# Small inputs in one transfer, shorter chains of small operations, and fewer identity products in a conditional residual network

**Trace summary.** One profiled execution on the slowest core, in us unless ns is written; L12 is line 12 of the kernel. 1 busy time (PEld: TensorE's weight loads), 2 busy tenths in 40 slices (PEclk: granted clock), 3 DMA queues, 4 the chain that ended last, 5 costly groups with the idle time before them and its releaser, 6 DMA issues.

```text
span 290.5 us, 4913 instructions
## 1 busy us (share of the span) xinstructions
PE 284.2 (98%) x1555; PEld 232.8 (80%) x1555; DVE 174.5 (60%) x294; ACT 132.7 (46%) x235; POOL 50.8 (17%) x64
## 2 busy tenths in 40 slices
PE   8999999999999999999999999999999999999994
PEld 3698888887888888888888878888788888888783
DVE  5999999968986553335433464957276453342342
ACT  2789878437755444234442354542153433232232
POOL 0201000049997000000000000000699000000000
PEclk9999999999999999999999999999999999999999
DMA  6965232224415434432343332122755424500003
GB/s 157 399 228 177 87 104 63 84 68 132 138 39 184 125 131 144 128 106 83 120 147 128 116 126 66 59 88 76 210 171 192 153 71 144 181 2 1 0 2 144
DMA packets 22220, 34.69 MB, mean 119 GB/s; under 512 B 3700, under 2 KB 12020, under 8 KB 22196
## 3 DMA queue, kind: packets, MB, share of 16 engines
q1 hardware_dynamic: 21092, 34.04, 36.4%
q10 hardware_dynamic: 1104, 0.35, 0.5%
HBM read 32.29 MB, written 2.10 MB: 118 GB/s over the span
## 4 chain that ended last, share of the span: by engine, by line
PE 94%; DMA 3%; SPq 1%; issue 0%; DVE 0%; DVEq 0%
PE ps L365 27%; PE ps L366 26%; PE ps L367 26%; PE ps L510 4%; DMA y<-x_dram 3%; PE ps L393 3%; PE ps L571 2%; PE ps L537 2%; PE ps L562 1%; PE ps L471 1%; PE ps L446 1%; PE ps L618 0%; PE ps L592 0%; PE ps L591 0%; PE ps L483 0%; PE ps L482 0%
## 5 line engine op out<-in xcount | busy, mean ns | idle before, releaser
L365 PE MATMUL ps<-y_hi,wgu_hi 128*128 128x512 f32 x176 | 69.0, 392 | 0.2
L366 PE MATMUL ps<-y_lo,wgu_hi 128*128 128x512 f32 x176 | 68.8, 391 | 0.0
L367 PE MATMUL ps<-y_hi,wgu_lo 128*128 128x512 f32 x176 | 68.5, 389 | 0.0
L1159 DVE TENSOR_TENSOR act<-silu_g,ps 128x512 f32<-128x512 f32 x22 | 15.1, 686 | 59.3 <-PE ps L510 48.4
L688 ACT ACTIVATE act_hi<-act 128x512 fp32r<-128x512 f32 x22 | 13.9, 633 | 63.6 <-DVE act L1159 63.6
L367 PEld LDWEIGHTS ps<-y_hi,wgu_lo 128*128 128x128 f32 x176 | 33.1, 188 | 7.1
L365 PEld LDWEIGHTS ps<-y_hi,wgu_hi 128*128 128x128 f32 x176 | 33.0, 188 | 7.0 <-issue 0.9
L366 PEld LDWEIGHTS ps<-y_lo,wgu_hi 128*128 128x128 f32 x176 | 33.1, 188 | 5.9
L365 PE MATMUL ps<-act_hi,wd_hi 128*128 128x512 f32 x88 | 34.9, 397 | 0.0
L366 PE MATMUL ps<-act_lo,wd_hi 128*128 128x512 f32 x88 | 34.5, 392 | 0.0
L367 PE MATMUL ps<-act_hi,wd_lo 128*128 128x512 f32 x88 | 34.3, 390 | 0.0
(11 more groups left out here) (158 smaller groups left out, 462.0 us busy)
## 6 DMA issues: line engine op xcount, KB each, us to landing
wgu<-wgu_dram SPq DMA_DIRECT2D x22, 512.0 KB, 3.3
blr<-bgu_dram SPq DMA_DIRECT2D x88, 64.0 KB
wd<-wd_dram SPq DMA_DIRECT2D x22, 256.0 KB, 3.7
y<-x_dram SPq DMA_DIRECT2D x4, 512.0 KB, 8.1
out_dram<-y SPq DMA_DIRECT2D x7, 256.0 KB, 3.3
w<-w_dram SPq DMA_DIRECT2D x2, 512.0 KB, 8.2
w_room<-w_dram SPq DMA_DIRECT2D x2, 512.0 KB, 10.1
bdr<-bd_dram SPq DMA_DIRECT2D x8, 128.0 KB
```

The lines of the kernel that those rows point to most:

```text
L365: nc.tensor.matmul(out, w_hi, r_hi, start=start, stop=False, skip_group_check=True)
L366: nc.tensor.matmul(out, w_hi, r_lo, start=False, stop=False, skip_group_check=True)
L367: return nc.tensor.matmul(out, w_lo, r_hi, start=False, stop=stop, skip_group_check=True)
L1159: TT(act[:, j % ACTS], silu_g[:, s], ps[:, UP], ALU.mult).then_inc(v_act, 1)
```

**Timings so far.**

- median of 3 runs: 293.77 us (292.32, 293.77, 293.79)
- the profiled execution: 292.29 us, span 290.5 us
- PE busy: 284.2 us, 98% of the span
- DVE, ACT, POOL (GpSimd) busy: 174.5, 132.7, 50.8 us
- chain that ended last: PE 94%, DMA 3% (y<-x_dram)
- waits of PE on others up to 75 us: 1.2 us idle tile, 0.3 us x, 0.2 us lora

**Computes.**

```python
x = x + L0(x)   # x @ W.T + 2 * sum_e gate[b,t,e] * (x @ A_e.T) @ B_e.T ; gates: softmax of the top 2 of
                # logits = x @ Wr.T + 5 * one_hot(language id)
x = x + L1(x)   # weight + lora, per group of 128 normalised by exp(scale_log), quantised to an 8-entry
                # codebook (thresholds are midpoints of cb / max|cb|), rescaled, + lora;  x @ w_eff.T
x = x + L2(x)   # down(silu(gate(x)) * up(x)), 512 -> 1376 -> 512, each of the three with a per-sample
                # low-rank adapter (rank 16)
x = x + L3(x)   # low-rank adapter only: (x @ B_sel.T) @ A_sel.T, rank 16, chosen by sample
```

**Modification.** Six edits. (1) scale_log, the codebook and the language ids (already as integers in the same bytes) are columns of consts and come with its transfer; aw is laid out so that each partition reads one contiguous row. (2) keep_warm runs 7 and 2 products in place of 11 and 8. (3) The codebook chain and the router bias on DVE have fewer operations; the bias is moved ahead of the weight additions. (4) The identity addition to w0 and the low half of b0 are done by POOL, between its own identity additions of layer 1. (5) At the end, y and the down result are added for outputs 1 and 3 by DVE instead of PE, so that 8 identity products are left of 12. (6) The chain tm, t_hi, td and the products L618 are cut into two halves of 256 columns, and L618 goes by column half first, then by output.

```diff
-        consts = sb("consts", [P, P + H + 2 * E + 2])
+        consts = sb("consts", [P, P + H + 3 * E + 2 + KC * KC + NB])
         ident = consts[:, 0:P]
         e_iota = consts[:, P:P + E]
         e_rank = consts[:, P + E:P + 2 * E]
         minus_b_lo = consts[:, P + 2 * E:P + 2 * E + 1]
         minus_t_lo = consts[:, P + 2 * E + 1:P + 2 * E + 2]
-        masks = P + 2 * E + 2
+        small = P + 2 * E + 2
+        slog = consts[:, small:small + KC * KC]
+        cbk = consts[:, small + KC * KC:small + KC * KC + NCB]
+        lang_i = consts[:, small + KC * KC + NCB:small + KC * KC + NCB + NB].bitcast(I32)
+        masks = small + KC * KC + NCB + NB
...
-            sp.dma_start(aw[:], chunks(t["aw"])).then_inc(ld_aw, 16)
+            sp.dma_start(aw[:], t["aw"].rearrange("p (c n) -> p c n", c=KC)).then_inc(ld_aw, 16)
...
-            keep_warm(7, 11)
+            keep_warm(7, 7)
             pe.wait_ge(ld_l1, 16)
             for o in range(KC):
                 nc.tensor.matmul(ps[:, o], lora1[:, 0, o * P:(o + 1) * P], lora1[:, 1],
                                  start=True, stop=True).then_inc(s_delta, 1)
-            keep_warm(7, 8)
+            keep_warm(7, 2)
...
-                    out = ps[:, 4 + b // 2, (b % 2) * AW:(b % 2 + 1) * AW]
+                    out = ps[:, 4 + b // 2, b % 2 * (D // 2):b % 2 * (D // 2) + AW]
...
-                pe.wait_ge(v_b0, 1)
+                pe.wait_ge(p_b0, 1)
...
-                for o in range(KC):
-                    if o % 2 == 0:
-                        add(o, y_hi[:, o, half(1)], y_lo[:, o, half(1)], True)
-                    add(o, dn_hi[:, o], dn_lo[:, o], o % 2 == 1)
-                for o in range(KC):
-                    out_three(1, o, banks[o])
+                for o in (0, 2):
+                    add(o, y_hi[:, o, half(1)], y_lo[:, o, half(1)], True)
+                    add(o, dn_hi[:, o], dn_lo[:, o], False)
+                pe.wait_ge(p_a3, 4)
+                for p in range(2):
+                    pe.wait_ge(v_tl, 2 + p)
+                    cols = slice(p * 2 * BT, (p + 1) * 2 * BT)
+                    for o in range(KC):
+                        last = nc.tensor.matmul(ps[:, banks[o], cols], a3[:, 2 + p, o * P:(o + 1) * P], td[:, cols],
+                                                start=(o % 2 == 1 and p == 0), stop=True, skip_group_check=True)
+                        if p == 1:
+                            last.then_inc(s_o3, 1)
...
-                act_e.wait_ge(v_own, c // 2 + 1)
+                act_e.wait_ge(p_own, c // 2 + 1)
...
-            act_e.dma_start(cbk[:], t["cb"].partition_broadcast(P)).then_inc(ld_cb, 16)
-            act_e.dma_start(slog[:].rearrange("p (c g) -> p c g", g=KC),
-                            t["slog"].rearrange("(c p) n -> p c n", p=P)).then_inc(ld_slog, 16)
             act_e.dma_start(consts[:, 0:masks], t["consts"][:, 0:masks]).then_inc(ld_c, 16)
-            act_e.dma_start(lang_i[:], t["lang"].partition_broadcast(P)).then_inc(ld_lang, 16)
-            act_e.wait_ge(ld_slog, 16)
-            nc.scalar.activation(scale[:], slog[:], ACT.Exp).then_inc(a_es, 1)
+            act_e.wait_ge(ld_c, 16)
+            nc.scalar.activation(scale[:], slog, ACT.Exp).then_inc(a_es, 1)
...
-            ranks_hi(2)
+            for p in range(2):
+                cols = slice(p * 2 * BT, (p + 1) * 2 * BT)
+                act_e.wait_ge(v_tm, 2 + p)
+                cast(t_hi[:, cols], tm[:, cols]).then_inc(a_th, 1)
...
-            dve.wait_ge(ld_cb, 16)
-            link(TS(c_abs, cbk[:], -1.0, None, ALU.mult))
-            link(TT(c_abs, c_abs, cbk[:], ALU.max))
-            link(nc.vector.tensor_reduce(cbt[:, 5, 0:1], c_abs, AX_X, ALU.max))
+            dve.wait_ge(ld_c, 16)
+            link(nc.vector.tensor_reduce(cbt[:, 5, 0:1], cbk, AX_X, ALU.max, apply_absolute_value=True))
             link(TS(cbt[:, 5, 0:1], cbt[:, 5, 0:1], 1e-8, None, ALU.max))
             link(nc.vector.reciprocal(cbt[:, 5, 1:2], cbt[:, 5, 0:1]))
-            link(TS(c_n, cbk[:], cbt[:, 5, 1:2], None, ALU.mult))
+            TS(c_abs, cbk, cbt[:, 5, 1:2], 0.5, ALU.mult, ALU.mult)
+            link(TS(c_n, cbk, cbt[:, 5, 1:2], None, ALU.mult))
             TT(step[:, 0:7], c_n[:, 1:8], c_n[:, 0:7], ALU.subtract)
-            link(TT(thr[:, 0:7], c_n[:, 1:8], c_n[:, 0:7], ALU.add))
-            link(TS(thr[:, 0:7], thr[:, 0:7], 0.5, None, ALU.mult))
-            link(nc.vector.tensor_copy(u[:, 3:4], thr[:, 3:4]))
+            link(TT(thr[:, 0:7], c_abs[:, 1:8], c_abs[:, 0:7], ALU.add))
+            nc.vector.tensor_copy(u[:, 3:4], thr[:, 3:4])
...
-                dve.wait_ge(ld_lang, 16)
-                link(nc.vector.tensor_copy(lang_f[:], lang_i[:]))
-                dve.wait_ge(ld_c, 16)
-                link(TT(bias[:], lang_f[:].unsqueeze(2).to_broadcast([P, NB, E]),
+                link(TT(bias[:], lang_i.unsqueeze(2).to_broadcast([P, NB, E]),
                         e_iota.unsqueeze(1).to_broadcast([P, NB, E]), ALU.is_equal))
-                link(TS(bias[:], bias[:], 5.0, None, ALU.mult))
...
-                link(TT(lg.rearrange("p (k b) e -> p k b e", b=2), bias[:].rearrange("p (k b) e -> p k b e", b=2),
-                        hl[:, :, :, E * R:AW], ALU.add))
+                link(nc.vector.scalar_tensor_tensor(
+                    lg, bias[:], 5.0, hl[:, :, E * R:AW], ALU.mult, ALU.add))
...
-            def own_blocks(c):
-                dve.wait_ge(ld_w0[c // 2], 16)
-                TT(w0_own[:, c:c + 2], w0_own[:, c:c + 2], ident.unsqueeze(1).to_broadcast([P, 2, P]),
-                   ALU.add).then_inc(v_own, 1)
...
+            router_bias()
             for o in range(2):
                 whole_weight(o).then_inc(v_w1n, 1)
                 dve.wait_ge(v_w1n, o + 1)
                 link(TT(groups(w1n[:, o]), groups(w1n[:, o]), by_group(rscale, o), ALU.mult))
-            router_bias()
...
-            own_blocks(0)
             y_lo_of(0, 0, 2)
             y_lo_of(0, 0, 3)
-            own_blocks(2)
...
-            dve.wait_ge(a_b0, 1)
-            lo_of(b0_lo[:], b0, b0_hi[:]).then_inc(v_b0, 1)
...
-            ranks_stacked(2, s_t3, 2, SPARE, 2.0)
             dve.wait_ge(v_yf, 2 * KC)
+
+            def with_down(o):
+                TT(y[:, o, half(1)], y[:, o, half(1)], ps[:, DOWN + o], ALU.add).then_inc(v_sum, 1)
+
+            with_down(1)
+            dve.wait_ge(s_t3, 2)
+            for p in range(2):
+                cols = slice(p * 2 * BT, (p + 1) * 2 * BT)
+                nc.vector.scalar_tensor_tensor(tm[:, cols], ps[:, SPARE, cols], 2.0, pair_mask[:, cols],
+                                               ALU.mult, ALU.mult).then_inc(v_tm, 1)
+            for p in range(2):
+                cols = slice(p * 2 * BT, (p + 1) * 2 * BT)
+                dve.wait_ge(a_th, 2 + p)
+                nc.vector.scalar_tensor_tensor(td[:, cols], t_hi[:, cols].bitcast(F32), minus_t_lo, tm[:, cols],
+                                               ALU.mult, ALU.add).then_inc(v_tl, 1)
+            with_down(3)
+            dve.wait_ge(v_sum, 2)
             for o, bank in ((1, UP), (3, DOWN)):
                 dve.wait_ge(s_o3, KC + o + 1)
                 TT(y[:, o, half(1)], y[:, o, half(1)], ps[:, bank], ALU.add).then_inc(v_out, 1)
...
                 TT(own, own, ident, ALU.add).then_inc(p_one, 1)
+                if o == 1:
+                    for c in (0, 2):
+                        pool.wait_ge(ld_w0[c // 2], 16)
+                        TT(w0_own[:, c:c + 2], w0_own[:, c:c + 2], ident.unsqueeze(1).to_broadcast([P, 2, P]),
+                           ALU.add).then_inc(p_own, 1)
+                    pool.wait_ge(a_b0, 1)
+                    TT(b0_lo[:], b0, b0_hi[:].bitcast(F32), ALU.subtract).then_inc(p_b0, 1)
...
-        "aw": np.concatenate([a["L0_cond_A"].reshape(E * R, D), a["L0_cond_Wr"]]).T,
+        "aw": np.concatenate([a["L0_cond_A"].reshape(E * R, D), a["L0_cond_Wr"]]).reshape(AW, KC, P).transpose(
+            2, 1, 0).reshape(P, KC * AW),
```

More of the change, by code:

```diff
@@ L84, in program @@
         minus_t_lo = consts[:, P + 2 * E + 1:P + 2 * E + 2]
-        masks = P + 2 * E + 2
+        small = P + 2 * E + 2
[3 more added lines that the diff above has]
+        masks = small + KC * KC + NCB + NB
         pair_mask = consts[:, masks:masks + H]
-        lang_i = sb("lang_i", [P, NB], I32)
-        lang_f = sb("lang_f", [P, NB])
         bias = sb("bias", [P, NB, E])
@@ L102, in program @@
         b0_lo = sb("b0_lo", [P, D], F32R)
-        slog = sb("slog", [P, KC * KC])
         scale = sb("scale", [P, KC * KC])
@@ L106, in program @@
         low = sb("low", [P, KC * KC])
-        cbk = sb("cbk", [P, NCB])
         cbt = sb("cbt", [P, 6, NCB])
@@ L174, in program @@
         assert cursor[0] <= nc.sbuf_usable_end
-        ld_aw, ld_l1, ld_c, ld_masks, ld_cb, ld_slog, ld_lang, ld_b0, ld_idx = (
-            sem(n) for n in ("ld_aw", "ld_l1", "ld_c", "ld_masks", "ld_cb", "ld_slog", "ld_lang", "ld_b0", "ld_idx"))
```

(21 more changed lines are left out.)

**Forecast.** TensorE was taken as the bound, busy 98% of the span and unbroken from the router to the last 9 us. 293.77 - 0.5 (start) - 1.0 (tail) = 292.3; stated 292.1 us, range 290.6 to 293.5.

**Outcome.** The kernel now needs 0.52% more time.

The changed kernel takes 294.46 us (median of 9 runs, 292.38 to 295.75), the kernel before 292.46 us on the same chip (9 runs, 292.15 to 294.49). The ratio is 1.0052, with a 95% interval of 1.0032 to 1.0071: slower by about 1.5 us. The medians lie 2.0 us apart; the ratio compares all nine runs with all nine, and the runs of the kernel before lie in two clusters, which makes its median a poor measure of so small a difference. The profiled execution of the changed kernel took 295.22 us.

A forecast was written before the change was run, and what follows sets the result against it.

The forecast's parts named there:

- a start shorter by 0.5 us: Before the router: x landing 0.7 us earlier, less 0.2 us for w0, makes the start 0.5 us shorter.
- a tail shorter by 1.0 us: Last 9 us: four fewer identity products (0.94 us) and the halved chain end the final DVE addition about 1.0 us earlier.
- the shorter idle blocks let TensorE take x as soon as it lands: Before the router: with x 0.7 us earlier, the shorter keep-warm lets PE take it; no separate cost subtracted.
- strongest way to a slower kernel: Before lora and router: PE pauses about 1 us, clock rises later or falls, lora doubles; about 295.5 us; slower chance 0.09.
- moving b0's low half to GpSimd lies beside TensorE and gives nothing: At the start: b0's move, like the shorter DVE chains, lies beside PE and gives nothing.
- x lands 0.7 us earlier: Input transfers before the router: some 770 tiny packets and 384 short aw rows leave the queues, so x lands 0.7 us earlier.
- GpSimd's two additions to w0 take about 1.5 us each and cost 0.2 us: At the start: POOL's w0 parts come just about when PE asks, 7.65 us after x; 0.2 us taken off.
- The base of the sum: Whole kernel: the starting time of 293.77 us, from which 0.5 and 1.0 us were subtracted to give 292.3 us.

**Why the prediction was wrong.**

The prediction said 292.1 us, a little faster, from a start shorter by 0.5 us and a tail shorter by 1.0 us. The measured ratio is 1.0052 (interval 1.0032 to 1.0071), about 1.5 us slower. The main cause is the shortened idle blocks, by the traces the first of them: TensorE still runs at its lower level when the lora products and the first router products come. The second cause is the work moved to GpSimd. Each alone makes the kernel before slower: with only the idle blocks cut to 7 and 2 it took 296.77 us against 293.16 us (ratio 1.0112), with only the move to GpSimd 294.83 us against 292.98 us (ratio 1.0056). Put back in the changed kernel, the old idle blocks bring the ratio from 1.0052 to 1.0017, and the move undone as well brings it to 0.9983 (292.62 us against 292.98 us, interval 0.9963 to 1.0002).

- **That the shorter idle blocks let TensorE take x as soon as it lands: wrong, and the largest error.** The step looked at when the idle block ends, not at what it does to the products behind it, and so put the cost of the cut at nothing. With 7 idle products TensorE is still at its lower level when the lora products come, and they take 7.19 us instead of 3.70; the first router products run at half pace as well, and the first base product starts at 21.48 us instead of 18.51. All three traces with 7 in the first block show 7.19 us, and all five with 11 show 3.70 to 4.18 us. The prediction named this as its strongest way to a slower kernel, at about 295.5 us, but gave slower only 9 in 100. What it expected there was that pauses of about 1 us keep the clock down or bring it down; in the changed kernel the pause ahead of the lora products was 0.20 us, and with blocks of 7 and 8 it was 0.06 us and the products still took 7.19 us. The level had not fallen, it had not yet risen, and no long pause was needed. That the profiled execution took 295.22 us, near the 295.5, is partly luck: the median is 294.46 us. The page "TensorE: Matmul & The Clock Gate" of the Trainium skill, section "What's actually happening", says that the default state is throttled and activity releases the throttle; the traces agree, with the same kernel text at 3.70 us or 7.19 us by the number of idle products ahead.

- **That moving b0's low half to GpSimd lies beside TensorE and gives nothing: wrong for the move, which costs.** While GpSimd makes b0's low half (1.44 us), the one small VectorE operation that starts in that time takes 1.27 us instead of 0.17, and it lies in the chain to the router's gates; a second one behind it takes 0.42 us instead of 0.23 beside GpSimd's identity additions, which the move has pushed to this time. In the kernel before with the move alone the gated values begin 1.2 us later (28.77 us instead of 27.55) and TensorE waits 0.62 us for them; in the changed kernel with its idle products restored it waits 0.5 us. The middle of the kernel, from the first base product to the last rank products, is 1.8 us longer with the move alone. The part of it that comes with waits for the silu values is not shown to be the move's, as the kernel before with only the idle blocks cut has the same waits. In the changed kernel as it is, TensorE comes 3 us late and does not wait for the gated values. The page "SBUF — State Buffer" of the Trainium skill, section "Who interferes with whom", says that tensor_scalar can enter a two-port mode in which it shares a port pair with GpSimd, that whoever issues first holds the pair for the whole instruction, and that the other fully blocks. The trace agrees in its times, which do not show the ports themselves: the VectorE operation ended 0.03 us after GpSimd's.

- **That x lands 0.7 us earlier: right in direction, a little large.** Where TensorE does wait for x in the changed kernel (with idle blocks of 11 and 2), the router starts at 10.57 us instead of 11.11, 0.54 us earlier. The queues carried 21021 packets instead of 22220, but no run changed the inputs alone. In the changed kernel itself TensorE was late and began the router at 12.51 us without a wait for x, so this was worth nothing.

- **That GpSimd's two additions to w0 take about 1.5 us each and cost 0.2 us: the cost did not come.** They took 1.05 and 0.90 us in the changed kernel and up to 2.17 us in another trace, and TensorE waited for no part of w0 in any.

- **That the tail is 1.0 us shorter: right in direction, too large.** Four identity products fewer gave what was counted: from the first identity product to the first of the last products it is 1.87 us instead of 2.81 (285.83 to 287.70 against 282.31 to 285.12), 0.94 us. But these last products now go by column half first, so each output is complete only in the second pass; from their start to the end of the last addition it takes 2.26 us instead of 2.01, and 0.25 us is given back. The span from the last rank products to its end is about 0.6 us shorter in every trace with the new tail (11.5 against 12.0 us).

- **The base of the sum.** It was 293.77 us, the median of three runs; nine runs gave 292.46 us. The sum itself comes to 292.3 us, and the last 0.2 us down to 292.1 has no term.

In the profiled executions the gains show: with both causes undone the start is 0.55 us and the tail 0.6 us shorter, the middle 0.2 us longer, and the span 0.9 us shorter (289.6 against 290.5 us). The times are less sure, as the interval given above includes no change, and that profiled execution was the fastest of its ten. How much of the 1.5 us belongs to each cause can't be given as a sum, since a late TensorE hides the delay of VectorE. One thing more is open: two of ten runs of the changed kernel with blocks of 7 and 8 took 292.70 and 293.44 us, the others 296.56 us or more. The cost of a short block may thus come in some executions and not in others; every profiled execution with a block of 7 paid it.

**What to carry to other kernels.**

An idle product in front of the real work is not to be judged by when it ends but by the pace of the products after it: before such a block is cut, compare the duration of one identical product at both ends of the block, in several executions, as the moment of full pace moved from 3.9 to 7.0 us under the same 11 idle products. Work moved from VectorE to GpSimd is not free when a dependent chain of small VectorE operations runs at that time; look for a small operation whose duration equals what is left of GpSimd's. And count the slack of such a chain first: here the gated values were done at 28.97 us for use at 29.53 us, so a delay of 1.2 us used up the slack and cost TensorE the rest.

**What the runs showed of the hardware.**

The granted clock was listed as 1.00 in a stretch in which router products came at 15 in 3.00 us instead of 26; only the durations showed the level. The moment at which TensorE reached its full pace differed much: 3.9 to 4.5 us in four traces with 11 products in the first block and 7.0 us in the fifth, 15.8 to 16.7 us in the three with 7. A pause of 1.07 us, once at full pace, did not lower it. A 128x8 VectorE operation took 1.27 us beside a GpSimd subtraction, more than seven times its 0.17 us; but not each one is held up: beside GpSimd's next addition a reciprocal of the same size kept its 0.20 us.
